# A four-layer graph network in float32: blocks of 512 rows instead of 1024, layer 0 by columns, later layers in zigzag rows

## The edit

Units are now blocks of 512x512, also 1 MB (128x2048). Eight groups of 512 rows take the place of four of 1024. In the new sweep of 100 loads, 36 blocks are only summed along their rows, by turns on ScalarE and on VectorE, from the layout in which rows lie on partitions; all 64 products of layer 0 are made there, column by column, each column as soon as the degrees of its group are known; 28 of these blocks give their row sums by matmuls with a one-hot column (`pick`). Then 213 loads follow for the other 256 products: 43 serve two products, 170 one. PSUM holds four accumulators of 512 columns (a fifth for layer 0), three banks for gates and one for outputs; an accumulator that is needed for another group is copied or added to `partial` and taken up again later. `raw` has 5 buffers, and 4 more until late in the sweep; `a_high` keeps 3, `a_low` has 2 in place of 3. The identity of layer 0 is added to the diagonal blocks on GpSimd, which also adds the bias of layer 0 to `x` and computes the shift of the normalization. Matmul shapes of the products stay as they were.

```diff
-GC = 1024
+GC = 512
-JB = 2
-RAW = 4
-SPLIT = 3
+JB = GC // P
+BLK = JB * GC
+RAW = 5
+EARLY = 4
+HIGH = 3
+LOW = 2
...
+def sweep():
+    out = [Load("sum", 0, j) for j in range(NG)]
+    def multiply(i, k):
+        out.append(Load("both" if i > k else "use", i, k, [L0]))
+    sums = [Load("sum", i, j) for i in range(1, NG) for j in range(i, NG)]
+    done, due = 0, LEAD
+    for k in range(NG - 2):
+        for n, i in enumerate([k + 1, *range(k + 1), *range(k + 2, NG)]):
+            rate = (NG - 1 - LEAD) / HALF if k == 0 and n < HALF else (NG - 1 - k - (n >= HALF)) / NG
+            while done < round(due - 1e-6):
+                out.append(sums[done])
+                done += 1
+            multiply(i, k)
+            due += rate
+    multiply(7, 6)
+    out += sums[done:]
+    for i in range(6):
+        multiply(i, 6)
+    for i in range(6):
+        multiply(i, 7)
+    for i, k in ((6, 6), (6, 7), (7, 7)):
+        multiply(i, k)
+    return out
+def visits():
     out = []
+    def use(products, *blocks):
+        out.extend(Load("use", i, j, products) for i, j in blocks)
+    def turn(i, *groups):
+        out.extend(Load("turn", i, j, [L2T]) for j in groups)
+    use([L1], *((i, j) for j in range(NG) for i in range(2)))
+    for i in range(2, NG):
+        use([L1], *((i, j) for j in range(max(i - 2, 0), NG)))
+        use([L1, L2], *((i, j) for j in range(i - 2)))
+    turn(7, *range(6))
+    use([L2], (7, 5), (6, 4), (6, 5))
+    turn(7, 6)
+    use([L2], (7, 6), (6, 6), (5, 3), (5, 4), (5, 5))
+    turn(7, 7)
+    use([L2], (7, 7))
+    for i in range(NG - 2, -1, -1):
+        turn(i, *range(NG))
+        if i < 5:
+            use([L2], *((i, j) for j in range(max(i - 2, 0), i + 1)))
+        use([L2, L3], *((i, j) for j in range(NG - 1, i, -1)))
+    use([L3], (6, 6), (6, 5), (6, 4), (6, 3), (6, 2), (6, 1), (5, 5), (5, 4), (0, 0), (1, 1), (1, 0))
+    for i in (2, 3, 4):
+        use([L3], *((i, j) for j in range(i, -1, -1)))
+    use([L3], (5, 3), (5, 2), (5, 1), (5, 0), (6, 0))
+    use([L3], *((7, j) for j in range(NG - 1, -1, -1)))
+    return out
+LEAD, HALF = 3, NG // 2
...
+BANKS = 4
+MORE_BANKS = 1
+BANK_REST = 2
...
+def runs():
...
+        for p in x.products:
+            key = p, x.i
+            if key not in held:
+                free = [b for b in range(BANKS + MORE_BANKS * (p == L0)) if all(r.bank != b for r in held.values()) and freed[b] + BANK_REST < u]
+                if not free:
+                    idle = [k for k in held if (k[0] not in x.products or k[1] != x.i) and (p == L0 or held[k].bank < BANKS)]
+                    idle = [k for k in idle if held[k].last + BANK_REST < u]
+                    k = max(idle, key=lambda k: next(v for v in visits_of[k] if v >= u))
+                    r = held.pop(k)
+                    free = [r.bank]
+                b = min(free, key=lambda b: freed[b])
+                r = Run(p, x.i, u)
+                r.bank, r.before = b, owner[b]
+                owner[b] = r
+                held[key] = r
+                out.append(r)
+            held[key].last = u
+            if visits_of[key][-1] == u:
+                freed[held.pop(key).bank] = u
     for r in out:
...
+TURN_MIX_AT, GRU_AT, GRU_NORM_AT, GRU_LOW_AT = 8, 10, 13, 14
+RESIDUAL_AT, STATS_AT, NORM_AT, LOW_AT = 3, 3, 7, 8
...
         def _(sp):
+                if at.kind == "sum":
+                    source = a_cols[at.j * NG + at.i]
+                elif at.kind == "turn":
+                    source = a_cols[at.i * NG + at.j]
+                else:
+                    source = a_rows[at.i * NG + at.j]
+                read_out(sp, BEFORE[unit])
+                sp.dma_start(slot(unit), source).then_inc(landed[SLOT[unit]], 16)
...
         def _(pool):
...
+                nc.gpsimd.tensor_tensor(rstd[:, here, :], veps[:, here, :], mhalf[:, :], ALU.pow).then_inc(rstd_ready, 1)
+                if k >= NG:
+                    pool.wait_ge(rstd_ready, k + 1)
+                    nc.gpsimd.tensor_tensor(shift[:, here, :], shift[:, here, :], rstd[:, here, :], ALU.mult)\
+                        .then_inc(shift_ready, 1)
...
+                d = scale[L0][:, bass.ts(g, GB)]
+                nc.gpsimd.tensor_tensor(d, d, mhalf[:, :], ALU.pow).then_inc(d_ready, 1)
...
+            def add_diag(unit):
+                land(pool, unit)
+                for b in range(JB):
+                    here = slot(unit)[:, b * (GC + P):b * (GC + P) + P]
+                    last = nc.gpsimd.tensor_tensor(here, here, ident[:, :], ALU.add)
+                last.then_inc(diag_added, 1)
...
+            def add_bias(g):
+                pool.wait_ge(rows_in, 48)
+                pool.wait_ge(normed, g + 1)
+                nc.gpsimd.tensor_tensor(group(x, g), group(x, g),
+                                        brow[:, BR0, :].unsqueeze(1).to_broadcast([P, GB, F]), ALU.add)\
+                    .then_inc(bias_added, 1)
...
         def _(act):
...
+                if at.kind == "sum":
+                    if SUM_BY[unit] != "act":
+                        continue
+                    land(act, unit)
+                    wait(act, rows_saved, at.i - 1)
+                    for b in range(GB):
+                        here = slot(unit)[:, bass.ts(b, GC)]
+                        last = nc.scalar.activation(here, here, ACT.Copy,
+                                                    accum_out=rpart[:, at.i % 2, b, at.j:at.j + 1])
+                    last.then_inc(act_sums, 1)
+                    continue
...
         def _(dve):
...
+            def row_save(g):
+                dve.wait_ge(act_sums, sums_before(ROW_END[g], "act"))
+                dve.wait_ge(dve_sums, sums_before(ROW_END[g], "dve"))
+                mine = rsum[:, bass.ts(g, GB)]
+                parts = rpart[:, g % 2, :, g:NG]
+                step(nc.vector.tensor_reduce(mine, parts, AX.X, ALU.add))
+                if g > 0:
+                    dve.wait_ge(row_spread, g)
+                    step(nc.vector.tensor_tensor(mine, mine, out_ps[:, bass.ts(g, GB)], ALU.add))
+                nc.vector.tensor_scalar(scale[L0][:, bass.ts(g, GB)], mine, 1.0, None, ALU.add).then_inc(rows_saved, 1)
...
+            def column_add(k):
+                dve.wait_ge(column_done, k + 1)
+                wait(dve, row_spread, k + 1)
+                if k == 0:
+                    ins = nc.vector.tensor_copy(rsums, gates_ps[0:NG, 1, :])
+                else:
+                    ins = nc.vector.tensor_tensor(rsums, rsums, gates_ps[0:NG, 1, :], ALU.add)
+                ins.then_inc(rows_added, 1)
...
             def residual(e):
+                target = blocks(new_n) if e.p == L3 else xg
+                for b in range(GB):
+                    n = e.g * GB + b
+                    last = nc.vector.scalar_tensor_tensor(
+                        out=target[:, b, :], in0=out_ps[:, bass.ts(b, P)], scalar=scale[e.p][:, n:n + 1],
+                        in1=brow[:, BR3, :] if e.p == L3 else xg[:, b, :], op0=ALU.mult, op1=ALU.add)
+                last.then_inc(out_read, 1)
+                dve.wait_ge(out_read, out_no(e) + 1)
+                if e.p == L3:
+                    nc.vector.scalar_tensor_tensor(out=xg, in0=blocks(new_n), scalar=0.0, in1=xg, op0=ALU.max,
+                                                   op1=ALU.add).then_inc(x_out, 1)
...
-                products = LOADS[unit][3]
-                new = raw[:, unit % RAW, :]
-                dve.wait_ge(landed[unit % RAW], 16 * (unit // RAW + 1))
-                if products:
-                    s = SPLIT_NO[unit]
-                    dve.wait_ge(act_unit, s + 1)
-                    wait(dve, pe_unit, s - SPLIT + 1)
-                    nc.vector.tensor_tensor(a_low[:, s % SPLIT, :], new, a_high[:, s % SPLIT, :].bitcast(F32),
-                                            ALU.subtract).then_inc(dve_unit, 1)
-                elif unit == REST[LOADS[unit][0]][0]:
-                    wait(dve, rows_folded, LOADS[unit][0])
-                    nc.vector.tensor_copy(ybuf[:, :], new).then_inc(dve_unit, 1)
-                else:
-                    dve.wait_ge(dve_unit, unit)
-                    nc.vector.tensor_tensor(ybuf[:, :], ybuf[:, :], new, ALU.add).then_inc(dve_unit, 1)
+                at = LOADS[unit]
+                if at.kind == "sum":
+                    if SUM_BY[unit] != "dve":
+                        continue
+                    land(dve, unit)
+                    wait(dve, rows_saved, at.i - 1)
+                    nc.vector.tensor_reduce(rpart[:, at.i % 2, :, at.j], slot(unit).rearrange("p (b c) -> p b c", c=GC),
+                                            AX.X, ALU.add).then_inc(dve_sums, 1)
+                    continue
+                s = SPLIT_NO[unit]
+                dve.wait_ge(act_unit, s + 1)
+                wait(dve, pe_unit, s - LOW + 1)
+                nc.vector.tensor_tensor(a_low[:, s % LOW, :], slot(unit), a_high[:, s % HIGH, :].bitcast(F32),
```

(210 more changed lines are left out.)

711 lines of the change are left out of this document (318 added, 393 removed).

## What the kernel has to compute

```python
h = relu(layernorm(x))                                   # layer 0 (L0)
A_hat = adj + eye; d = A_hat.sum(axis=1) ** -0.5
x = x + ((d[:, None] * A_hat * d[None, :]) @ h) @ W.T + b
h = relu(layernorm(x))                                   # layer 1 (L1), a GRU cell
msg = relu((adj @ h) @ W_msg.T + b_msg)
gi, gh = msg @ W_ih.T + b_ih, h @ W_hh.T + b_hh          # each is split in three: r, z, n
r, z = sigmoid(gi_r + gh_r), sigmoid(gi_z + gh_z)
n = tanh(gi_n + r * gh_n)
x = x + (1 - z) * n + z * h
h = relu(layernorm(x))                                   # layer 2 (L2 and, with adj.T, L2T)
x = x + (adj / rowsum(adj)) @ h @ W_in + (adj.T / rowsum(adj.T)) @ h @ W_out
h = relu(layernorm(x))                                   # layer 3 (L3)
A_prime = a * adj + (1 - a) * eye
x = x + relu((A_prime / rowsum(A_prime)) @ h @ W.T + b)
```

## Where the time went without the edit

| | before |
|---|---|
| time, median of 3 runs | 1194.82 us (1191.74 to 1195.97) |
| the profiled execution's span | 1195.0 us |
| TensorE matmul (PE) busy | 1067.3 us, 89%, 4624 instructions |
| TensorE weight load (PEld) busy | 842.2 us, 70% |
| VectorE (DVE) busy | 865.8 us, 72% |
| ScalarE (ACT) busy | 635.8 us, 53% |
| GpSimd (POOL) busy | 69.7 us, 6% |
| DMA | 324.58 MB, mean 272 GB/s |

### One profiled run, no edit

The page is one execution under the profiler, slowest core; times in us unless marked ns, Lnnn a source line. Parts: engine busy times, 40 slices in busy tenths (PEclk is TensorE's granted clock), DMA queues, the critical chain, the costliest instruction groups (busy, mean ns, idle before and its releaser), DMA issues.

```text
span 1195.0 us, 12058 instructions
## 1 busy us (share of the span) xinstructions
PE 1067.3 (89%) x4624; PEld 842.2 (70%) x4624; DVE 865.8 (72%) x826; ACT 635.8 (53%) x719; POOL 69.7 (6%) x28
## 2 busy tenths in 40 slices
PE   0047998998999989999999989999999999999996
PEld 0035776677878877767776768867788878887885
DVE  4968787579756488775567977876855884378996
ACT  0022444365433467664455767765745773377773
POOL 0111112010101010000101010010100010001000
PEclk9967999889999999999999999999999999999999
DMA  9978888577655478664455779986866986578985
GB/s 353 377 284 328 333 333 302 211 256 276 221 191 183 176 282 334 264 247 169 153 206 196 263 290 352 352 316 237 316 252 238 361 324 234 197 288 319 365 316 168
DMA packets 49607, 324.58 MB, mean 272 GB/s; under 512 B 5136, under 2 KB 9488, under 8 KB 10640
## 3 DMA queue, kind: packets, MB, share of 16 engines
q1 hardware_dynamic: 49552, 323.84, 73.1%
HBM read 321.72 MB, written 2.10 MB: 271 GB/s over the span
## 4 chain that ended last, share of the span: by engine, by line
issue 74%; PE 10%; DVE 8%; POOL 3%; DMA 2%; ACT 2%; SPq 1%; POOLq 0%; DVEq 0%; ACTq 0%
PE acc L994 4%; DVE ybuf L871 3%; PE acc L1019 2%; DMA raw<-a_rows 2%; DVE a_low L864 2%; POOL rstd L475 2%; PE E L886 1%; ACT a_high L605 1%; POOL dgrp L480 1%; SPq L452 1%; PE E L923 1%; ACT work L509 1%; DVE stats L622 1%; DVE work L637 0%; PE E L909 0%
## 5 line engine op out<-in xcount | busy, mean ns | idle before, releaser
L864 DVE TENSOR_TENSOR a_low<-raw,a_high 128x2048 fp32r<-128x2048 f32 x264 | 600.8, 2288 | 232.3 <-ACT a_high L605 134.1
L605 ACT CAST a_high<-raw 128x2048 fp32r<-128x2048 f32 x200 | 379.3, 1910 | 228.8 <-PE acc L1019 126.1
L994 PE MATMUL acc<-a_high,h_high 128*128 128x512 f32 x1280 | 409.1, 401 | 24.4 <-ACT a_high L605 13.9
L994 PE MATMUL acc<-a_high,h_low 128*128 128x512 f32 x1280 | 399.2, 393 | 0.0
L1019 PE MATMUL acc<-a_low,h_high 128*128 128x512 f32 x1280 | 339.5, 394 | 15.1 <-DVE a_low L864 15.0
L994 PEld LDWEIGHTS acc<-a_high,h_high 128*128 128x128 f32 x1280 | 238.4, 189 | 85.4 <-ACT a_high L605 17.8
L1019 PEld LDWEIGHTS acc<-a_low,h_high 128*128 128x128 f32 x1280 | 240.1, 189 | 76.2 <-DVE a_low L864 26.3
L994 PEld LDWEIGHTS acc<-a_high,h_low 128*128 128x128 f32 x1280 | 242.8, 190 | 52.0
L600 ACT ACTIVATE a_high<-raw 128x1024 fp32r<-128x1024 f32 x128 | 134.1, 1050 | 80.9 <-PE acc L1019 77.8
L475 POOL TENSOR_TENSOR rstd<-veps,mhalf 128x8 f32<-128x8 f32 x16 | 54.3, 3392 | 896.5 <-DVE veps L631 896.5
L871 DVE TENSOR_TENSOR ybuf<-ybuf,raw 128x2048 f32<-128x2048 f32 x36 | 82.5, 2291 | 14.8 <-DMA raw<-a_rows 12.6
(11 more groups left out here) (88 smaller groups left out, 420.8 us busy)
## 6 DMA issues: line engine op xcount, KB each, us to landing
raw<-a_rows SPq DMA_DIRECT2D x240, 1024.0 KB, 5.5
raw<-a_cols SPq DMA_DIRECT2D x64, 1024.0 KB, 4.8
out<-x SPq DMA_DIRECT2D x4, 512.0 KB, 7.9
par<-params SPq DMA_DIRECT2D x1, 707.5 KB, 16.3
brow<-rows SPq DMA_DIRECT2D x2, 64.0 KB, 5.6
x<-x_in SPq DMA_DIRECT2D x1, 0.5 KB, 15.3
alpha_col<-alpha SPq DMA_DIRECT2D x1, 0.5 KB, 5.5
```

Of the source, the lines that this page charges most:

```text
L605: nc.scalar.copy(a_high[:, s % SPLIT, :], raw[:, unit % RAW, :]).then_inc(act_unit, 1)
L864: nc.vector.tensor_tensor(a_low[:, s % SPLIT, :], new, a_high[:, s % SPLIT, :].bitcast(F32), ALU.subtract).then_inc(dve_unit, 1)
L994: nc.tensor.matmul(acc[:, r.bank, bass.ts(c, BANK)], part[:, b, :], a_high[:, slot, column(jb, c)], start=unit == r.first and jb == 0 and ...
```

## Timing with the edit

The edit saved 2.8% of the run time.

The kernel after takes 1162.74 us (median; 1159.38 to 1162.95), the kernel before on the same chips 1195.39 us: a ratio of 0.972, 95% interval 0.9699 to 0.9741, 32.7 us less. The forecast was 1120 us, with a range from 1095 to 1152 us; the time lies above the range.

The account below looks back on a forecast made before the run. The prediction took DMA to bound the new sweep and TensorE the rest: 305 us sweep + 696 products + 90 gates, messages, projections and transposes + 22 stalls + 7 last epilogue = 1120 us, range 1095 to 1152 us.

Parts of the forecast that it names:

- the side: Whole kernel: faster, chance 0.95; within 0.3% 0.02; slower 0.03.
- the degrees hold TensorE back at the start: Start of kernel before: TensorE does nothing in the first 40 us and waits 67.5 us for VectorE's row sums.
- TensorE bounds the layers behind the sweep: After the sweep: 256 products remain, 2.72 us of TensorE each, 696 us.
- the first product at 38 us: Start of layer 0: eight blocks and the lead of three give 31 us, with the degrees' chain and the norm 38 us.
- the length of the sweep: New sweep: bound by DMA, 100 loads and 3 MB at 371 falling to about 350 GB/s, about 305 us.
- 174 us of products and 51 us of sums: TensorE in the sweep: 64 x 2.72 us of products, 224 sum matmuls of 0.227 us; it idles some 40 us more.
- the lower clock: In the sweep: a lower clock, such as the 0.74 of before, is partly hidden by TensorE's idle time.
- new stalls: After the sweep: 22 us, from VectorE needing 2.29 us a split against 2.72 us of a single product.
- the last epilogue: End of the kernel: 7 us.
- the gates, projections and transposes: Gates, messages, projections and transposes, little changed: 90 us in the sum.
- the two buffers: `a_low` with two buffers instead of three, 0.43 us a unit left for epilogues; counted within the 22 us of stalls.

## Looking back

### Why the prediction was right on the side and wrong in the size

**The main cause.** The change makes the kernel 32.7 us faster because the products of layer 0 begin at 41.6 us in place of 85.9 us. With the change kept but the first product put back to 82.0 us (and a third buffer for partial row sums, which that takes), the kernel took 1187.8 us, so that 25.0 of the 32.7 us went. By 320 us the kernel after has done 59.25 products of a unit and the kernel before 48; the difference, at 2.72 us each, is 30.6 us. Behind 320 us both take 3.22 us a product. Of the other 7.7 us some 5 may be the start as well, by an estimate: 82.0 us is still 3.9 us earlier than before, and the last 13 us of delay cost 17.7 us. What the fewer float32 folds and the order by columns gave was not taken apart.

**The bound and the direction held.** The forecast said that the degrees hold TensorE back at the start, that TensorE bounds the layers behind the sweep, and that the change moves the start and takes no products away. It put the first product at 38 us; it came at 41.6.

**The step that failed: the length of the sweep.** The forecast called the new sweep bound by DMA at about 305 us and let TensorE's work hide in it. The loads were faster than it assumed, 403 GB/s up to 110 us in place of 371 falling to 350: the 104.9 MB of the sweep and 2.8 MB of `x` and parameters would take 267 us at that rate. Yet the 64 products of layer 0 are done only at about 335 us (252 of their 256 matmuls by `a_low` by then, the last four start at 335.3 us). That is 30 us late, the larger part of the 42.7 us miss. Behind 110 us the loads are not the limit: they run at 333 and then 282 GB/s, the DMA engines busy for 0.87 and 0.75 of the time, while TensorE is busy in 196 of 210 us. TensorE needs 41.6 us to start, 174 us of products and 51 us of sums, as forecast, and then what the sum left out or took to be hidden: 52 small float32 matmuls that spread the row sums over the partitions, 0.98 us for four at full clock in the chain, 13 us; the lower clock, which the forecast called partly hidden, 16 us (the busy times of the three windows from 40 to 320 us times what their granted clocks of 0.93, 0.90 and 0.97 lack); 23 us of waits between the first product and 320 us; and four groups of projections of layer 0, 0.89 us each, 3.6 us. With these the sum is 322 us; the last 13 us are not attributed. The resources were not hidden in each other but shared: with 168 of the 224 matmuls for sums left out, 32.6 us of busy time, the kernel took 1150.2 us, 12.6 less. With the first product 27 us later it took 1170.1 us, 7.4 more. A sweep bound by DMA alone would have shown nothing in either.

**Late in the sweep VectorE binds.** It is busy in 24.7 of the 25 us from 320 to 345 us, TensorE in 22.2 (window, then busy PE, PEld, DVE, ACT and POOL, clock, DMA share, GB/s):

```profile
320.00:345.00 25.00, 22.19 (x103) 16.79 (x102) 24.69 (x56) 20.88 (x47) 13.88 (x12) 1.00 0.69 251
```

The chain of waits there holds VectorE and no other engine, with these shares and pieces (start, length, what):

```profile
by line: DVE a_low L951 54.8%; issue 13.9%; DVE x L861 12.6%; DVE stats L721 10.6%; DVE partial L818 8.5%; DVE h_low L734 5.5%; DVE mv L725 4.7%; DVE veps L730 0.8%; DVE shift L729 0.4%; DVEq L455 0.2%
...
321.36 1.05 DVE x L861 x4
322.43 0.88 DVE stats L721 x4
324.50 2.06 DVE a_low L951
```

The groups of layer 0 all finish in the last column, so their residuals, statistics and low parts come one behind another between single splits.

**The term that was too small: stalls after the sweep.** The forecast gave 22 us to new stalls and 7 us to the last epilogue. From about 335 us to the end are 826 us; 256 products at 2.72 us are 696, the gates, projections and transposes by their lengths in the chain 84 us (0.86 us for each of 56 gate and message matmuls, 0.89 for each of the 28 groups of projections behind 335 us, 0.44 for each of 24 groups of transposes), where the forecast had 90. That leaves 46 us for stalls and the end, 17 more than the forecast's 29; TensorE stands idle in 30.5 of them, and the other 15 are not attributed. One cause is shown: with three buffers of `a_low` in place of two, paid for by one buffer of `raw`, the kernel took 1150.7 us, 12.1 less. The forecast named the two buffers and priced them together with the rest too low. Nor did the idle time grow: behind 320 us TensorE is idle for 33.3 us in the kernel before and for 31.7 us in the kernel after.

**GpSimd's share is small.** With a quarter of the diagonal adds the kernel took 1157.4 us, 5.3 less, which is not clear of noise. The small work of TensorE after the sweep counts in full: with two of the seven float32 products of each group's GRU left out the kernel took 1146.5 us, 16.3 less, against 13.8 us by the lengths of those matmuls.

The Trainium skill bears on that last price: "FP8 and Floating Point Precision", section "TensorE Precision Notes", says that a true FP32 product takes four passes through the array. The trace agrees nearly: 0.86 us for 512 columns in float32, 0.227 us for a matmul of the products, 3.8 times.

### What to carry to other kernels

Price a stretch in which several engines are near full by what each does in it, small float32 matmuls and lower clock included, and do not let the work of one vanish behind the bound of another: here 32.6 us less work for one of three was worth 12.6 us. An earlier start of the engine that bounds the rest pays only as far as loads can feed it; find the point from which a delay is no longer made up, here the start from which TensorE already runs without a wait. When units get finer and accumulators more, count the buffers that the change takes away elsewhere: the third buffer of the low part was worth 12 us more than the fifth load buffer that stood in its place.

### What the runs showed of the hardware

A pause can cost TensorE more than its own length. In the kernel after TensorE was busy in 3.70 of the 6 us from 177 to 183 us, having waited 2.3 us at once for a split, and was then granted half clock, 1.2 GHz, for 7 us (columns as in the windows above):

```profile
177.00:183.00 6.00, 3.70 (x17) 2.76 (x15) 5.97 (x10) 4.14 (x14) 0.88 (x1) 0.96 0.82 339
183.00:190.00 7.00, 7.00 (x24) 5.87 (x25) 2.42 (x4) 0.00 (x0) 1.01 (x2) 0.50 0.86 335
```

In the chain of waits the four matmuls that start at 182.87 us take 2.08 us, the same four at 152.11 us 0.93 us:

```profile
152.11 0.93 PE acc L1081 x4
...
182.87 2.08 PE acc L1081 x4
```

A busy time of 7.00 in 7 us therefore does not mean that TensorE did 7 us of work at full clock. Not every pause had this cost: behind 320 us TensorE waited 27.2 us in pieces of at most 3.1 us, and the mean granted clock from 320 to 1140 us was 1.00. The Trainium skill, "TensorE: Matmul & The Clock Gate", section "What's actually happening", says that throttling is the default state and that activity releases it, down to 1.2 GHz when idle; the 0.50 of this row agrees, behind a wait.

The loads reached 403 GB/s over the first 110 us with nine buffers for them, and 393 GB/s with eight (the kernel with one buffer of `raw` less and one of `a_low` more). The kernel before, with four, had 333 GB/s in the same stretch; how much of that is the number of buffers and how much the order in which they come free was not tried.
